# Token mixing with scores made in pairs, four norm operations on GpSimd, and a new order of places

## The diff under test

Scores are made for two tiles (both halves of the queries) at once: two matmuls of `k_both` with `q_hi` over 128 rows, then two of the high part of K alone with `q_lo`, one in rows 0 to 63 and one in rows 64 to 127. The product of the two low parts is left out. ScalarE keeps the high part of K in a tile of its own (`k_hi`) and copies its upper half into `k_both`. The scores' ring has four banks, the products one. From the batch with index 3 on, GpSimd does the four operations of the norm that read and write SBUF with 512 columns: subtraction of the mean, square, multiplication by the factor, and the low part. The other work of a batch gets other places.

```diff
-    Z_RING = 3
+    Z_BANKS = (0, 1, 2, 4)
+    Z_RING = len(Z_BANKS)
+    Y_BANK = 3
...
+    POOL_FROM = 3
...
-        PE_TILE = {9: 0, 10: 1, 12: 2, 13: 3}
-        DVE_TILE = {11: 0, 12: 1, 13: 2, 14: 3}
+        PE_TILE = {4: 0, 5: 1, 7: 2, 9: 3}
+        DVE_TILE = {6: 0, 7: 1, 9: 2, 11: 3}
...
             def _(pool):
...
                 split_weights(nc.gpsimd, Links(pool, s_split), m, bias_part, bias_left)
+                G = nc.gpsimd
+                for b in range(POOL_FROM, B):
+                    turn = b - POOL_FROM + 1
+                    pool.wait_ge(s_mean, turn)
+                    G.tensor_tensor(ln.centred[:], ln.h[:], over_tokens(ln.mean[:]), ALU.subtract).then_inc(s_cent, 1)
+                    pool.wait_ge(s_cent, turn)
+                    pool.wait_ge(s_n, b)
+                    G.tensor_tensor(ln.square[:], ln.centred[:], ln.centred[:], ALU.mult).then_inc(s_sq, 1)
+                    pool.wait_ge(s_r, turn)
+                    G.tensor_tensor(ln.square[:], ln.centred[:], over_tokens(ln.r[:]), ALU.mult).then_inc(s_nm, 1)
+                    pool.wait_ge(s_nh, b + 1)
+                    G.tensor_tensor(ln.split[:, :, D:2 * D], ln.square[:], ln.split[:, :, 0:D], ALU.subtract
+                                    ).then_inc(s_n, 1)
...
-                    z = bank[n % Z_RING][:]
-                    for q, stop in ((q_hi, False), (q_lo, True)):
-                        last = mm(z, k_both[k][:, s * P:(s + 1) * P], q[k][:, half * HALF:(half + 1) * HALF],
-                                  start=not stop, stop=stop)
-                    last.then_inc(s_s, 1)
+                    keys = slice(s * P, (s + 1) * P)
+                    z = [bank[Z_BANKS[(n + half) % Z_RING]][:] for half in range(2)]
+                    for half in range(2):
+                        mm(z[half], k_both[k][:, keys], q_hi[k][:, half * HALF:(half + 1) * HALF], start=True, stop=False)
+                    for half in range(2):
+                        rows = slice(half * D, (half + 1) * D)
+                        mm(z[half], k_hi[k][rows, keys], q_lo[k][rows, half * HALF:(half + 1) * HALF],
+                           start=False, stop=True).then_inc(s_s, 1)
...
-                        if b >= 2:
-                            pe.wait_ge(s_yT, b - 1)
+                        if b:
+                            pe.wait_ge(s_yT, b)
...
-                    if t == 1:
+                    if t == 2:
                         pe.wait_ge(s_yT, b + 1)
...
-                    if t == 12:
+                    if t == 14:
                         pe.wait_ge(s_n, b + 1)
...
-                    if t == 5:
+                    if t == 3:
                         pe.wait_ge(s_xk, b + 1)
...
-                    if t == 9:
+                    if t == 12:
                         act.wait_ge(s_nm, b + 1)
                         S.activation(ln.split[:, :, 0:D], ln.square[:], ACT.Identity).then_inc(s_nh, 1)
-                    if t == 13:
+                    if t == 15:
                         act.wait_ge(s_nT, b + 1)
...
-                        high = (q_hi if which == "q" else k_both)[k]
+                        high = (q_hi if which == "q" else k_hi)[k]
...
+                        if which == "k":
+                            act.wait_ge(s_hi, 4 * b + n + 1)
+                            S.copy(k_both[k][0:D, cols], k_hi[k][0:D, cols]).then_inc(s_top, 1)
...
+                        mean = TS(ln.mean[:], ln.total[:], 1.0 / D, None, ALU.mult)
+                        if pooled:
+                            mean.then_inc(s_mean, 1)
+                        else:
+                            own.made(mean)
-                    if t == 5:
+                    if t == 6 and not pooled:
...
-                    if t == 7:
-                        own.wait()
+                    if t == 8:
+                        if pooled:
+                            dve.wait_ge(s_sq, b - POOL_FROM + 1)
+                        else:
+                            own.wait()
                         own.made(V.tensor_reduce(ln.squares[:], ln.square[:], AX.X, ALU.add))
...
-                    if t == 8:
+                    if t == 10:
 
                         dve.wait_ge(s_sd, b + 1)
                         own.made(V.reciprocal(ln.r0[:], ln.dev[:]))
...
-                            low = high = k_both[k][D:2 * D, cols]
+                            low, high = k_both[k][D:2 * D, cols], k_hi[k][D:2 * D, cols]
```

More of the change, by code:

```diff
@@ L382, in token_mixing @@
     NT = 2 * NB
-    Z_RING = 3
+    Z_BANKS = (0, 1, 2, 4)
+    Z_RING = len(Z_BANKS)
+    Y_BANK = 3
     G_RING = 4
-    LINKS = 11
+    POOL_FROM = 3
+    LINKS = lambda b: 11 if b < POOL_FROM else 7
+    links_before = lambda b: sum(LINKS(k) for k in range(b))
     with ctx:
@@ L393, in token_mixing @@
         k_both = [sb(f"k_both{k}", [P, T], F16) for k in range(2)]
+        k_hi = [sb(f"k_hi{k}", [P, T], F16) for k in range(2)]
+        s_top = sem("k_both_high_kept")
+        s_mean, s_cent, s_sq, s_r = (sem(n) for n in ("mean_for_pool", "centred_by_pool", "squared_by_pool", "factor_for_pool"))
         vo = [sb(f"vo{k}", [P, NB, D], F32) for k in range(2)]
@@ L460, in _, with scores @@
                 bank, mm = m.bank, nc.tensor.matmul
[L462 to L468, removed]
+                def scores(b, s):
+                    n, k = NT * b + 2 * s, b % 2
+                    if s == 0:
+                        pe.wait_ge(s_lo, 4 * b + 3)
+                        pe.wait_ge(s_top, 2 * b + 1)
+                    if s == NB // 2:
                         pe.wait_ge(s_lo, 4 * b + 4)
+                        pe.wait_ge(s_top, 2 * b + 2)
                     if n >= Z_RING:
-                        pe.wait_ge(s_g, n - Z_RING + 1)
-                    z = bank[n % Z_RING][:]
-                    for q, stop in ((q_hi, False), (q_lo, True)):
-                        last = mm(z, k_both[k][:, s * P:(s + 1) * P], q[k][:, half * HALF:(half + 1) * HALF],
-                                  start=not stop, stop=stop)
-                    last.then_inc(s_s, 1)
+                        pe.wait_ge(s_g, n + 2 - Z_RING)
+                    keys = slice(s * P, (s + 1) * P)
[6 more added lines that the diff above has]
+                           start=False, stop=True).then_inc(s_s, 1)
                 def product(b, t):
@@ L483, in product @@
                         pe.wait_ge(s_vk, b + 1)
-                        if b >= 2:
-                            pe.wait_ge(s_yT, b - 1)
+                        if b:
+                            pe.wait_ge(s_yT, b)
                     pe.wait_ge(s_g, n + 1)
-                    mm(bank[3 + k][half * D:(half + 1) * D, :], vo[k][:, s, :], gated[:, n % G_RING, :],
+                    mm(bank[Y_BANK][half * D:(half + 1) * D, :], vo[k][:, s, :], gated[:, n % G_RING, :],
                        start=(s == 0), stop=(s == NB - 1)).then_inc(s_av, 1)
@@ L499, in scores_ahead @@
                     b, t = divmod(NT * b + t + 2, NT)
-                    if b < B:
-                        scores(b, t)
+                    if b < B and t % 2 == 0:
+                        scores(b, t // 2)
                 def post(b, t):
                     k = b % 2
-                    if t == 1:
+                    if t == 2:
                         pe.wait_ge(s_yT, b + 1)
@@ L559, in _ @@
                 scores(0, 0)
-                scores(0, 1)
                 batches(scores_ahead, prep, post, products)
@@ L570, in post @@
                         act.wait_ge(s_av, NT * (b + 1))
-                        S.activation(yT[:], m.bank[3 + k][:], ACT.Identity, bias=m.bo_col[:, 0:1]).then_inc(s_yT, 1)
-                    if t == 7:
+                        S.activation(yT[:], m.bank[Y_BANK][:], ACT.Identity, bias=m.bo_col[:, 0:1]).then_inc(s_yT, 1)
+                    if t == 8:
                         act.wait_ge(s_var, b + 1)
                         S.activation(ln.dev[:], ln.var[:], ACT.Sqrt).then_inc(s_sd, 1)
-                    if t == 9:
+                    if t == 12:
                         act.wait_ge(s_nm, b + 1)
                         S.activation(ln.split[:, :, 0:D], ln.square[:], ACT.Identity).then_inc(s_nh, 1)
-                    if t == 13:
+                    if t == 15:
                         act.wait_ge(s_nT, b + 1)
@@ L599, in prep @@
                         which, half = QK_TILES[n]
-                        high = (q_hi if which == "q" else k_both)[k]
+                        high = (q_hi if which == "q" else k_hi)[k]
+                        cols = slice(half * HALF, (half + 1) * HALF)
                         act.wait_ge(s_tile, 4 * b + n + 1)
-                        S.activation(high[:, half * HALF:(half + 1) * HALF], m.bank[5 + n % 2][:], ACT.Identity,
+                        S.activation(high[:, cols], m.bank[5 + n % 2][:], ACT.Identity,
                                      scale=1.0 / MIX_SCALE).then_inc(s_hi, 1)
```

(39 more changed lines are left out.)

## What the kernel has to compute

```python
q = x @ Wq + bq
k = x @ Wk + bk
v = x @ Wv + bv
scores = jnp.einsum('btd,bsd->bts', q, k)
retained = jnp.einsum('bts,bsd->btd', d_gamma_batched * scores, v)
y = retained @ Wo + bo
out = jnp.where(y >= 0, y, prelu_a * y)
...
def _layernorm(x, axis=-1, eps=1e-05):
    m = jnp.mean(x, axis=axis, keepdims=True)
    v = jnp.var(x, axis=axis, keepdims=True)
    return (x - m) / jnp.sqrt(v + eps)
...
h = _L0_tok_ref(x, ...)
h = h + _L0_attn_ref(_layernorm(h, axis=-1), ...)
h = h + _L0_ffn_ref(_layernorm(h, axis=-1), ...)
```

## Where the time went without the edit

| what | value |
| --- | --- |
| time, median of three runs (lowest to highest) | 3946.29 us (3943.28 to 3951.18) |
| the profiled execution's own time | 3942.37 us |
| its span | 3940.6 us |
| TensorE matmul busy (PE) | 3751.8 us, 95% |
| VectorE busy (DVE) | 3135.7 us, 80% |
| ScalarE busy (ACT) | 2391.8 us, 61% |
| GpSimd busy (POOL) | 85.2 us, 2% |
| first and last copy of a batch's `yT` on ScalarE | 62.09 us and 409.34 us |
| first step of the encoders on ScalarE | 425.79 us |

### Its profile

How to read it: one execution, slowest core, us unless ns; L and a number is a source line. 1 busy time by engine, 2 the same in 40 slices (tenths; PEclk the granted TensorE clock), 3 DMA queues, 4 the chain that set the end, 5 groups by cost and what they waited for, 6 DMA issues and landing times. The chain is left out here.

```text
span 3940.6 us, 159991 instructions
## 1 busy us (share of the span) xinstructions
PE 3751.8 (95%) x61932; PEld 2744.1 (70%) x61932; DVE 3135.7 (80%) x21227; ACT 2391.8 (61%) x11882; POOL 85.2 (2%) x129
## 2 busy tenths in 40 slices
PE   6899899999999999999999899999999999999998
PEld 3233688888888888888888666666666666666664
DVE  5888899999999999999998677667776667776675
ACT  3223688888888888888888334444434444444443
POOL 6100000000000000000000000000000000000000
PEclk8999999999999999999999999999999999999999
DMA  3010000000000000000000000000000000000000
GB/s 90 18 26 20 8 3 3 3 3 3 3 3 3 3 3 3 3 3 3 3 3 5 4 8 8 6 6 8 8 8 6 8 6 8 8 8 6 6 8 7
DMA packets 49571, 34.01 MB, mean 9 GB/s; under 512 B 37661, under 2 KB 46877, under 8 KB 48806
## 3 DMA queue, kind: packets, MB, share of 16 engines
q1 hardware_dynamic: 48806, 23.77, 2.3%
HBM read 15.37 MB, written 8.39 MB: 6 GB/s over the span
## 5 line engine op out<-in xcount | busy, mean ns | idle before, releaser
L731 PE MATMUL bank<-xs,ident 128*128 128x128 f16 x15583 | 1413.9, 222 | 0.0
L731 PEld LDWEIGHTS bank<-xs,ident 128*128 128x128 f16 x15583 | 1010.1, 102 | 252.3 <-issue 230.0
L751 ACT ACTIVATE ifg_cell_dec<-bank 128x48 f32<-128x48 f32 x1024 | 215.1, 210 | 640.4 <-PE bank L743 640.4
L743 PE MATMUL bank<-enc_lo,u_hi 128*128 128x16 f16 x8192 | 528.9, 173 | 0.3 <-DVE enc_lo L803 0.3
L740 PE MATMUL bank<-enc_hi,u_lo 128*128 128x16 f16 x8192 | 527.2, 172 | 0.0
L766 DVE SCALAR_TENSOR_TENSOR terms_dec<-ifg_cell_dec 128x32 f32<-128x32 f32 x1024 | 196.7, 192 | 397.9 <-ACT ifg_cell_dec L751 386.7
L740 PE MATMUL bank<-enc_hi,u_hi 128*128 128x16 f16 x8192 | 500.5, 169 | 0.0
L740 PEld LDWEIGHTS bank<-enc_hi,u_lo 128*128 128x128 f16 x8192 | 338.8, 96 | 206.4 <-DVE enc_hi L797 171.9
L758 ACT ACTIVATE bank<-twice_cell_dec 128x16 f32<-128x16 f32 x1024 | 191.7, 187 | 402.2 <-DVE twice_cell_dec L772 402.2
L743 PEld LDWEIGHTS bank<-enc_lo,u_hi 128*128 128x128 f16 x8192 | 338.6, 96 | 67.8 <-DVE enc_lo L803 0.4
L740 PE MATMUL bank<-ring_hi,u_lo 128*128 128x16 f16 x4096 | 260.4, 172 | 102.0 <-DVE ring_hi L797 95.5
(11 more groups left out here) (268 smaller groups left out, 7889.5 us busy)
## 6 DMA issues: line engine op xcount, KB each, us to landing
g_rows<-tok_d_gamma_batched_dram SPq DMA_DIRECT2D x8, 512.0 KB, 6.5
x_rows<-in_x_dram SPq DMA_DIRECT2D x16, 256.0 KB, 3.1
kept_h<-tok_ln_h SPq DMA_DIRECT2D x32, 128.0 KB, 2.1
res<-kept_h SPq DMA_DIRECT2D x32, 128.0 KB
out_dram<-sums SPq DMA_DIRECT2D x32, 128.0 KB
raw_wd<-in_L_attn_Wd_dram SPq DMA_DIRECT2D x2, 256.0 KB
raw_experts<-in_L_ffn_W_dram SPq DMA_DIRECT2D x2, 256.0 KB
raw_u<-in_L_attn_Uf_dram SPq DMA_DIRECT2D x1, 256.0 KB
```

Source lines behind the costliest of these rows:

```text
L731: nc.tensor.matmul(spare, m.ident16[:], m.xs[:, 0, :, :].rearrange("p b t -> p (b t)"), start=False, stop=True, skip_group_check=True)
L743: last = nc.tensor.matmul(z[k], m.u_hi[c.d][:, g, :], h_lo, start=False, stop=True, skip_group_check=True)
L751: nc.scalar.activation(c.ifg_cell[:, 0:3, :], ifg, ACT.Tanh, scale=1.0 / Z_SCALE).then_inc(c.s_t_ifg, 1)
```

## A guess before measuring

TensorE and VectorE, both nearly full and waiting for each other in turn, bound token mixing; thirteen batches at 1.8 us (24), the first three's savings and the last norm's growth gave 25 us together: 3921 us, between 3903 and 3938.

## Timing with the edit

Change in run time: +0.67%.

The changed kernel takes 3976.50 us, median of four runs (3972.90 to 3978.62), against 3946.53 us for the kernel before (3943.28 to 3951.18): 1.0067 times as long, 95% interval 1.0055 to 1.0079. It is slower by about 30 us.

The account below looks back on a forecast made before the run.

Parts of the forecast that it names:

- a period of 20.5 us, 18.9 of TensorE's work and 1.6 for an uneven layout: Token mixing, each batch: period falls from 22.33 to 20.5 us, short of full relief as TensorE and VectorE are heavy in different places.
- if they overlap, each pair of tiles saves one pass ... 1.7 us a batch: Low half of the scores on TensorE: two overlapping 64-row products save a 0.22 us pass per pair, eight pairs a batch.
- VectorE loses 2.8 us, leaving 16.7; GpSimd takes 1.1 us an operation: Norm, from the fourth batch on: four operations of about 0.69 us leave VectorE; GpSimd takes about 1.1 us for each.
- the strongest way to be slower, GpSimd holding VectorE up: Rival in the batches: VectorE's small operations or waits for GpSimd cost 1 us more than saved, about 3959 us; slower: 0.05.
- the first three batches save 1 us each; the last norm grows by 1.6 us: Ends of token mixing: first three batches save about 1 us each; the last norm, hidden by nothing, grows by 4 x 0.4 us.

## Review

### Why the prediction was wrong

It forecast 3921 us, 25 us less; the kernel took 30 us more.

A batch has 16 places, one for each tile of scores, between which the engines do their other work.

**Main cause.** Two operations of TensorE got places in which they make it wait. Turning the batch's result y (transposing it) moved from place 1, where it filled part of the gap in which TensorE waits for VectorE at the head of a batch, to place 2 behind the gap; and `vo` moved from place 5 to place 3, right behind the transposes of x, so that TensorE waits for ScalarE's 1.01 us copy of them. TensorE's idle time went from 1.67 to 2.90 us a batch. With y turned at place 1 and `vo` made at place 4, and all else of the change left in, the time fell from 30 us above the kernel before to 8.6 us below it (ratio 0.9977). With y alone put back it was 11.8 us above, with `vo` alone moved 9.2 us above.

**Step: a period of 20.5 us, 18.9 of TensorE's work and 1.6 for an uneven layout.** This is the step that failed: the period was 23.35 us at full clock, 20.45 of work and 2.90 of waiting. The prediction said which places were heavy, but did not ask, at each moved operation, what its input waits for and which gap it left. That turned the sign. The forecast was off by 55 us: 38.6 are what the two places cost, clock included. With them mended the kernel was 8.6 us below the kernel before and not 25, and the missing 16 us fit the work that the scores did not lose: 1.55 us in each of 13 batches, 20 us by estimate.

**The clock, which the prediction left out.** In 6 of the 12 full periods from the third on (in the profiled execution), the granted clock was 0.93 on the mean of the batch: TensorE fell from 2.4 to 1.2 GHz for a stretch after the wait of 1.80 us at the head, and a pair of products took up to 1.95 us instead of 1.08. In such a batch the same matmuls were busy 1.3 to 1.6 us longer, some 9 us in all. Where y was turned in the gap, the wait was 1.19 us and the clock held; it also held with a wait of 1.69 us when the scores' second pass had its 128 rows back. The Trainium skill ("TensorE: Matmul & The Clock Gate", section "HAM oscillation — how this bites in real kernels") describes a kernel that loses the full clock again and again because TensorE waits for a DMA between groups of matmuls. The trace agrees in kind, with 6 falls in 12 batches, but not in size: the waits there are 3 to 5 us, and here one of 1.80 us was enough in half of the batches.

**Step: "if they overlap, each pair of tiles saves one pass ... 1.7 us a batch".** Mis-sized: it measured 0.25 us. The two 64-row products do overlap: the next matmul starts 0.32 us after them, where two products of all rows take 0.43. But the two high-part products before them now took 0.54 us instead of 0.44, so a pair of tiles costs 0.86 us against 0.87. With the second pass over all rows again, TensorE had 0.25 us more work a batch and the period was 0.14 us longer. The lost time sits at the changes between 128 rows and 64: the weights of the 64-row pass are loaded only when its matmuls start, those of a second pass over all rows 0.22 us ahead of its matmuls. The Trainium skill states a cause ("TensorEngine Tiling (Array Packing)", section "Key Properties"): "Mode switching requires drain". The trace agrees that a change costs time: 0.10 us before the halves (0.54 against 0.44), and 0.10 behind them (0.32, where one pass takes 0.22); that a drain is what takes it, no run here shows by itself.

**Step: VectorE loses 2.8 us, leaving 16.7; GpSimd takes 1.1 us an operation.** GpSimd's operations took 1.04 to 1.16 us, as estimated. VectorE lost 2.1 us, from 19.18 to 17.07: the four operations freed 0.60 us each and not 0.69, as neighbours overlap a little (19.46 us where VectorE does them in the new order), and the new order itself added 0.28. The relief was real: with VectorE doing the norm again, the changed kernel was 38.6 us above the kernel before instead of 30, and with the two operations back in good places GpSimd's share is worth 1.0 us a batch. It was outweighed by the new waits.

**Step: the strongest way to be slower, GpSimd holding VectorE up.** Not what happened. Taking GpSimd's share away made the kernel slower still, and in a batch at full clock neither TensorE nor VectorE has a wait that GpSimd ends.

**Steps: the first three batches save 1 us each; the last norm grows by 1.6 us.** The first was wrong: the first two periods, in which GpSimd still splits weights, cost 3.1 us more, and the third, with VectorE doing the norm in the new layout and a fall of the clock, 3.8 us more. The second was right: from the last `yT` to the first operation of the encoders on ScalarE it took 15.0 us, 1.7 more than before. The prediction's 1.6 us for the slower operations fit: with VectorE doing the norm in the new order, the stretch up to the last copy of the norm's output is as long as in the kernel before (11.75 us, against 13.43 with GpSimd).

### What to carry to other kernels

When two engines wait for each other in turn, an operation that is moved must be followed from both ends: which gap it filled where it stood, and which copy must land before it can start where it goes. Adding up busy time per place sees neither. And the change should be priced with the cost of changing the array's split, which here took back all but 0.01 us of what two half-height matmuls saved in a pair of tiles.

### What was not expected of the hardware

- TensorE's clock fell after waits of 1.80 us, at the head of 6 of 12 batches, and in the same periods not in the kernels with waits of 1.19 us, nor with 1.69 us when all passes had 128 rows. Which of the two, the longer wait or the 64-row passes, counts for how much stays open; the kernel before, without 64-row passes, also lost the clock while GpSimd split the weights, after waits of 2.50 and 2.08 us.
- A pass of two 128-row matmuls took 0.10 us longer when a 64-row pass came next (0.54 against 0.44 us).
- GpSimd, at 1.04 us against VectorE's 0.69 for the same operation, still saved 1.0 to 1.2 us a batch, though VectorE was at 19.4 of 22.8 us without its help: an engine that isn't full can still end the waits that count. In the changed kernel without GpSimd's share, TensorE had two more waits for VectorE, 0.41 and 0.71 us a batch.
